# A two-layer expert kernel: the first routed block split in two, and the issue orders redrawn

### What is the reference?

```python
# layer 0: one expert for each sample
h = gelu(einsum('bsh,bhi->bsi', x, Wi[expert_of]) + bi[expert_of][:, None, :])
o = einsum('bsi,bih->bsh', h, Wo[expert_of]) + bo[expert_of][:, None, :]
r = o + x
x = layernorm(r, eps=1e-12) * gamma[expert_of][:, None, :] + beta[expert_of][:, None, :]
# layer 1: norm, norm over the time steps of a sample, FiLM by subject, top 2 of 8 experts per token
h = layernorm(x, eps=1e-5) * ln_g + ln_b
h_norm = (h - h.mean(1)) * rsqrt(h.var(1) + 1e-8)
g, b = split(mlp_of(subj_emb[subject_of]))            # two small MLPs of two layers
h = h_norm * (softplus(g) + 1e-8)[:, None, :] + b[:, None, :]
gates, idx = top_k(softmax(h_flat @ router_w), 2);  gates /= gates.sum(-1)
hid = relu(h_flat @ exp_w1[e] + exp_b1[e]);  out_e = hid @ exp_w2[e] + exp_b2[e]
return x + sum over the token's two experts of gate * out_e
```

### What does the change do?

The tiles are blocked as 2, 2, 4, 4, 4 in place of 4, 4, 4, 4. The helpers of a block (`square_time`, `var_time`, `root_time`, `film`, `route`, `choose`, `copy_rows`, `gates`, `rank`, `place_pairs`, `scatter`) work on as many tiles as the block has. The phases of layer 1 stay 9, 8 and 22 windows; the first now needs blocks 0, 1 and 2. The lists of all five engines are written anew.

```diff
-    C = 512
-    NB = N // C
-    SB = C // S
-    TB = C // P
+    TILES = (2, 2, 4, 4, 4)
+    NB, TB = len(TILES), max(TILES)
+    TILE_AT = [sum(TILES[:b]) for b in range(NB + 1)]
+    C, SB = TB * P, TB * SPT
...
+    FIRST = 3
+    PHASE_AT = [0] + [whole2(b) for b in range(FIRST, NB)] + [NW2]
+    assert PHASES == [9, 8, 22]
...
@@ load_pairs (sync)
-                    for b in ((0, 1), (2,), (3,))[PHASE_AT.index(w)]:
-                        sp.wait_ge(scattered[b], 16 * TB * K)
+                    for b in range(FIRST) if w == 0 else (PHASE_AT.index(w) + FIRST - 1,):
+                        sp.wait_ge(scattered[b], 16 * TILES[b] * K)
...
@@ root_time (gpsimd)
-                G_.tensor_tensor(root[:], root[:], minus_half[:], ALU.pow)
+                G_.tensor_tensor(root[:, 0:TILES[b] * SPT], root[:, 0:TILES[b] * SPT], minus_half[:, 0:TILES[b] * SPT], ALU.pow)
...
@@ gpsimd list, from root2(3) on
-            root_time(0)
-            root1(4)
-            root_time(1)
-            root2(4)
-            root1(5)
-            scatter(0, 0, 5)
-            root1(6)
-            root2(5)
-            scatter(0, 5, 8)
-            scatter(1, 0, 1)
-            root2(6)
-            scatter(1, 1, 4)
-            root1(7)
-            scatter(1, 4, 5)
-            root1(8)
-            root_time(2)
-            scatter(1, 5, 8)
...
+            root_time(0)
+            root2(2)
+            root1(3)
+            root_time(1)
+            root2(3)
+            scatter(0, 0, 3)
+            root1(4)
+            scatter(0, 3, 4)
+            root_time(2)
+            root1(5)
+            scatter(1, 0, 3)
+            root2(4)
+            scatter(1, 3, 4)
+            root1(6)
+            root2(5)
+            scatter(2, 0, 4)
+            root1(7)
+            scatter(2, 4, 8)
+            root1(8)
+            root_time(3)
...
@@ tensor list, from down(9) on
-            turn_z(3)
-            sort_film()
-            up(10)
-            up(11)
-            route(0)
-            down(10)
-            down(11)
-            rank(0)
-            up(12)
-            up(13)
-            down(12)
-            up(14)
-            down(13)
-            route(1)
-            up(15)
-            turn_z(4)
-            rank(1)
...
-            up(21)
-            route(2)
-            down(20)
-            rank(2)
-            turn_z(7)
-            down(21)
-            turn_pairs(0)
-            count_pairs(1)
...
+            route(0)
+            down(8)
+            turn_z(2)
+            rank(0)
+            up(10)
+            down(9)
+            route(1)
+            turn_z(3)
+            down(10)
+            up(11)
+            up(12)
+            down(11)
+            rank(1)
+            up(13)
+            down(12)
+            down(13)
+            up(14)
+            route(2)
+            up(15)
+            down(14)
+            rank(2)
...
+            up(21)
+            down(20)
+            down(21)
+            turn_pairs(0)
+            route(3)
+            turn_z(7)
+            up2(0)
+            turn_pairs(1)
+            rank(3)
...
-            down2(4)
-            turn_pairs(8)
-            route(3)
-            down2(5)
-            up2(7)
-            rank(3)
+            turn_pairs(7)
+            route(4)
+            down2(5)
+            up2(7)
+            turn_pairs(8)
+            rank(4)
```

More of the change, by code:

```diff
@@ L72, in build @@
     TRASH = 1 + K * N
[L76 to L79, removed]
+    whole2 = lambda blocks: -(-(K * TILE_AT[blocks] * P - E * (P - 1)) // P)
+    FIRST = 3
+    PHASE_AT = [0] + [whole2(b) for b in range(FIRST, NB)] + [NW2]
+    PHASES = [end - begin for begin, end in zip(PHASE_AT, PHASE_AT[1:])]
+    LAST = len(PHASES) - 1
+    assert PHASES == [9, 8, 22]
     pair_rows = nc.dram_tensor("pair_rows", [E * RS, ROW], F32, kind="Internal").ap()
@@ L97, in windows_for @@
         return most
-    whole = [windows_for((b + 1) * SB) for b in range(NB)]
-    assert whole == [4, 8, 14, NW]
+    whole = [windows_for(SPT * TILE_AT[b + 1]) for b in range(NB)]
+    assert whole == [2, 4, 8, 14] + [NW]
     with ExitStack() as ctx:
@@ L240, in build @@
         slot_f = sb("slot_f", [P, TB, K])
-        slot = sb("slot", [P, NB, TB * K], I32)
-        rows = sb("rows", [P, NB, TB, K, ROW])
+        slot = sb("slot", [P, TT * K], I32)
+        rows = sb("rows", [P, TT, K, ROW])
         counts = sb("counts", [P, 2, E])
@@ L318, in phase_of @@
         def phase_of(w):
-            return next(h for h in range(3) if w < PHASE_AT[h + 1])
+            return next(h for h in range(LAST + 1) if w < PHASE_AT[h + 1])
         def load_word2(engine, words, w):
@@ L419, in _ @@
             load_w2(2)
+            load_w2(3)
+            store_y(2)
             load_in_first(15)
-            load_w2(3)
             load_in_first(16)
-            load_w2(4)
             load_in_first(17)
+            load_in_first(18)
+            store_y(3)
             store_y(4)
-            load_in_first(18)
-            load_w2(5)
+            store_y(5)
             load_in_first(19)
             load_in_first(20)
+            load_w2(4)
+            store_y(6)
             load_in_first(21)
-            load_w2(6)
-            store_y(5)
+            load_w2(5)
             load_window(0)
             load_window(1)
-            load_w2(7)
+            load_pairs(0)
+            load_w2(6)
             load_window(2)
             load_window(3)
-            store_y(6)
-            load_window(4)
-            load_pairs(0)
+            load_w2(7)
             load_pairs(1)
             load_pairs(2)
+            load_window(4)
+            load_pairs(3)
             load_window(5)
-            load_pairs(3)
             load_pairs(4)
+            store_y(7)
+            store_y(8)
+            load_pairs(5)
             load_window(6)
             load_window(7)
+            load_pairs(6)
             load_window(8)
-            load_pairs(5)
-            load_pairs(6)
             load_pairs(7)
-            store_y(7)
+            store_y(9)
             load_pairs(8)
+            store_y(10)
             load_window(9)
@@ L457, in _ @@
             load_window(12)
-            store_y(8)
+            load_window(13)
             load_pairs(9)
@@ L574, in root_time @@
                 pool.wait_ge(s["time_var"], b + 1)
-                G_.tensor_tensor(root[:], root[:], minus_half[:], ALU.pow).then_inc(s["time_root"], 1)
+                G_.tensor_tensor(root[:, 0:TILES[b] * SPT], root[:, 0:TILES[b] * SPT], minus_half[:, 0:TILES[b] * SPT], ALU.pow).then_inc(s["time_root"], 1)
             def scatter(b, first, last):
@@ L586, in scatter @@
                     t, k = divmod(i, K)
-                    pool.indirect_dma_start(pair_rows, bass.IndirectOffsetOnAxis(slot[:, b, i:i + 1], 0),
-                                            rows[:, b, t, k, :], None).then_inc(scattered[b], 16)
+                    at = TILE_AT[b] * K + i
+                    pool.indirect_dma_start(pair_rows, bass.IndirectOffsetOnAxis(slot[:, at:at + 1], 0),
+                                            rows[:, TILE_AT[b] + t, k, :], None).then_inc(scattered[b], 16)
             def store_out(w):
@@ L775, in number_rows @@
                 own.join()
-                tiles = row_number[:].rearrange("p (b t) -> p b t", b=NB)
-                V.tensor_scalar(rows[:, :, :, 0, D], tiles, float(K), 1.0, ALU.mult, ALU.add).then_inc(s["rows_numbered"], 1)
-                V.tensor_scalar(rows[:, :, :, 1, D], tiles, float(K), 2.0, ALU.mult, ALU.add).then_inc(s["rows_numbered"], 1)
+                V.tensor_scalar(rows[:, :, 0, D], row_number[:], float(K), 1.0, ALU.mult, ALU.add).then_inc(s["rows_numbered"], 1)
+                V.tensor_scalar(rows[:, :, 1, D], row_number[:], float(K), 2.0, ALU.mult, ALU.add).then_inc(s["rows_numbered"], 1)
             def moments(p, src, st, mv, var, eps):
@@ L867, in choose @@
-                V.tensor_tensor(chosen[:, b % 2, 1:, :], hot[:, :, 0, :], hot[:, :, 1, :], ALU.add)\
+                own.link(V.tensor_tensor(hot[:, 0:n], iota_expert[:].unsqueeze(1).unsqueeze(1).to_broadcast([P, n, K, E]),
+                                         top_at[:, 0:n, 0:K].unsqueeze(3).to_broadcast([P, n, K, E]), ALU.is_equal))
+                V.tensor_tensor(chosen[:, b % 2, 1:1 + n, :], hot[:, 0:n, 0, :], hot[:, 0:n, 1, :], ALU.add)\
                     .then_inc(s["chosen_ready"], 1)
@@ L870, in place_pairs @@
             def place_pairs(b):
+                n, at = TILES[b], TILE_AT[b] * K
                 dve.wait_ge(s["rank_mm"], b + 1)
[L872 to L875, removed]
@@ L876, in place_pairs @@
-                V.tensor_reduce(chosen[:, (b + 1) % 2, 0, :], chosen[:, b % 2].rearrange("p t e -> p e t"), AX.X, ALU.add)\
+                rank = bank[7][:, 144:144 + n * E].rearrange("p (t e) -> p t e", e=E)
```

(173 more changed lines are left out.)

229 lines of the change are left out of this document (105 added, 124 removed).

### Where does the old version spend its time?

How to read it: one execution, slowest core, us unless ns; L and a number is a source line. 1 busy time by engine, 2 the same in 40 slices (tenths; PEclk the granted TensorE clock), 3 DMA queues, 4 the chain that set the end, 5 groups by cost and what they waited for, 6 DMA issues and landing times. The chain is left out here.

```text
span 214.2 us, 5190 instructions
## 1 busy us (share of the span) xinstructions
PE 166.6 (78%) x1298; PEld 157.7 (74%) x1298; DVE 126.9 (59%) x605; ACT 95.1 (44%) x308; POOL 111.1 (52%) x169
## 2 busy tenths in 40 slices
PE   7799999999956998698898900298999999989000
PEld 5679999999946987597797900298999999988000
DVE  5443798979938498898867710054445555545154
ACT  2129545568426256357655200246665566644000
POOL 8831224286747837847770777342554445555300
PEclk9999999999997699999999965579999999999655
DMA  3999966599820108358266544147687877261295
GB/s 76 218 264 334 319 186 185 177 252 321 263 85 28 51 16 237 131 119 235 60 157 176 153 124 135 38 121 181 183 225 208 224 229 216 76 215 47 51 372 203
DMA packets 32477, 36.90 MB, mean 172 GB/s; under 512 B 4376, under 2 KB 21680, under 8 KB 32320
## 3 DMA queue, kind: packets, MB, share of 16 engines
q1 hardware_dynamic: 28816, 29.13, 49.0%
q0 software_dynamic: 3136, 7.40, 10.5%
q10 hardware_dynamic: 496, 0.04, 0.2%
HBM read 28.84 MB, written 7.71 MB: 171 GB/s over the span
## 5 line engine op out<-in xcount | busy, mean ns | idle before, releaser
L1200 ACT ACTIVATE hidden<-bank,b_c 128x128 f32<-128x128 f32 x156 | 44.1, 371 | 48.3 <-PE bank L1489 21.8
L592 POOL DMA_INDIRECT o_rows<-weighted,dest x39 | 37.4, 958 | 35.4 <-DVE weighted L944 30.2
L1489 PE MATMUL bank<-h_t,win_w 128*128 128x128 f32 x312 | 42.3, 281 | 16.3 <-issue 14.0
L1489 PEld LDWEIGHTS bank<-h_t,win_w 128*128 128x128 f32 x312 | 38.6, 195 | 17.3 <-issue 15.2
L1504 PE MATMUL bank<-w_sb,hidden 128*128 x312 | 42.3, 282 | 0.7 <-issue 0.6
L587 POOL DMA_INDIRECT pair_rows<-rows,slot x32 | 31.8, 995 | 15.4 <-issue 9.3
L1504 PEld LDWEIGHTS bank<-w_sb,hidden 128*128 128x128 f32 x312 | 38.9, 196 | 1.3 <-issue 1.3
L1143 ACT ACTIVATE hidden<-bank,bi_c 128x128 f32<-128x128 f32 x88 | 24.4, 373 | 22.4 <-PE bank L1392 16.3
L941 DVE TENSOR_TENSOR biased<-bank,b_all 128x128 f32<-128x128 f32 x39 | 11.3, 290 | 24.7 <-PE bank L1504 15.4
L1392 PE MATMUL bank<-x_t,win_w 128*128 (+1 forms) x176 | 25.1, 294 | 0.5 <-issue 0.3
L1410 PE MATMUL bank<-wo_sb,hidden 128*128 x176 | 24.2, 282 | 1.0 <-ACT hidden L1143 1.0
(11 more groups left out here) (237 smaller groups left out, 233.1 us busy)
## 6 DMA issues: line engine op xcount, KB each, us to landing
win_w<-in_L_cond_exp_w_dram SPq DMA_DIRECT2D x39, 256.0 KB
win_w<-in_L_cond_Wi_dram SPq DMA_DIRECT2D x22, 256.0 KB
pairs<-pair_rows SPq DMA_DIRECT2D x39, 65.0 KB
wo_sb<-in_L_cond_Wo_dram SPq DMA_DIRECT2D x8, 256.0 KB, 5.3
w_sb<-in_L_cond_exp_w_dram SPq DMA_DIRECT2D x8, 256.0 KB
o_all<-o_rows SPq DMA_DIRECT2D x4, 512.0 KB, 5.2
y_rows<-y SPq DMA_DIRECT2D x11, 128.0 KB
o_all<-in_x_dram SPq DMA_DIRECT2D x4, 256.0 KB, 5.2
```

Of the source, the lines that this page charges most:

```text
L592: pool.indirect_dma_start(o_rows, bass.IndirectOffsetOnAxis(dest[:, w:w + 1], 0), weighted[:, w % OUTS, :], None).then_inc(o_stored[w % OU ...
L1200: A.activation(hidden[:, w % 3, ft * P:(ft + 1) * P], bank[w % 2][:, ft * P:(ft + 1) * P], ACT.Relu, bias=b1_flat[:, bass.ds(bias, FT)][:, ...
L1489: last = mm(bank[w % 2][:, ft * P:(ft + 1) * P], win_w[:, (NW + w) % RING, ft * P:(ft + 1) * P], h_t[:, w % 3, :], start=True, stop=True)
```

### What were the times without the change?

| | us |
|---|---|
| median of 3 runs | 219.45 (216.99 to 219.6) |
| the profiled execution's own time | 216.07 |
| its span | 214.2 |

### Did it help?

The edit cost 1.8% of the run time.

The changed kernel took 224.97 us (median of 10 runs, 221.91 to 227.69) against 219.53 us before, timed in turn on the same chip. Disturbed executions are left out of the ratio: 1.018, with an interval of 1.012 to 1.024. It is slower, and outside the range of the prediction.

A forecast was written before the change was run, and what follows sets the result against it. The prediction took TensorE to bound layer 0, with the last block's scatters setting the end. It summed 219.5 less 7, plus 2 for vector work, plus 2 given back, to 216.5 us, between 211 and 221.5.

The forecast's parts named there:

- the stop at the second block's rank: Layer 0: TensorE's 4.34 us wait for the second block's copies would mostly go; with the slow matmuls, 7 us at most.
- the slow matmuls behind it: Layer 0, three groups of eight behind the second block's route: about 2.8 us of slowness would go with the stop.
- 2 us for the extra block's vector work: Layer 0, on a nearly full engine: one more round of the block's small vector work costs an estimated 2 us.
- 2 us for the later route of tiles 8 to 11: End of layer 0: the new lists put this route behind the last down, which gives back 2 us.
- The split spreads GpSimd's stores: GpSimd in layer 0: first tiles are scattered earlier and stores spread; part of the 7 us at most, no size of its own.
- The 14 us stop: Ahead of the last phase: 13.99 us for the last block's scatters, landing and reload; it stays, as that block stays as large.
- The end moves by as much as the last block's scatters move: Last phase: the 22 windows and closing sum are left alone, so the end shifts exactly as the last block's scatters do.
- It ends slower, 223 us: Layer 0: longer vector engine and GpSimd lists set the pace, last block's route 3 us later; slower by over 2% had 0.20.

The follow-up runs named there:

- the kernel with three early stores: Changed kernel with GpSimd's stores of windows 0, 1 and 2 moved ahead of the last block's eight scatters: 219.95 us, 1.017 of the kernel before.
- the kernel spaced at 2.08 us: Changed kernel with a small GpSimd operation behind each scatter and each of the first 12 stores: 228.8 us, 1.056 of the kernel before.

### Why was the prediction wrong?

The forecast was 216.5 us, within 211 to 221.5; measured were 224.97 us, 1.8% (1.2 to 2.4%) over the kernel before. The main cause: the new GpSimd list issues five scatters without a break from 96.0 us, and meanwhile the completion of layer 0's last turned windows reached ScalarE 3.9 us late; the last block was routed at 113.7 in place of 110.8 us. With only the eight scatters of tiles 8 to 11 spaced apart, the kernel took 216.72 us, 0.990 of the kernel before in place of 1.018. Step by step:

- **Layer 0 gets shorter because the stop at the second block's rank goes, with the slow matmuls behind it, 7 us at most.** The stop of 4.34 us went, and the last `down` ended at 85.5 in place of 94.2 us, though about 4 us of that is only work moved behind it. What the stop was made of was read wrongly: it was mostly late completions, and not the block's copies. VectorE stood 3.37 us until 62.91 us for a `down` that had ended at 59.45 us, during a run of five transfers (55.64 to 61.8 us). With every transfer of the kernel before spaced to one in 1.56 us its rank waited 1.01 us.
- **The gain reaches the last block's scatters, less 2 us for the extra block's vector work and 2 us for the later route of tiles 8 to 11.** Wrong. The scatters were to start 3 us earlier and started 1.5 us later (119.4 against 117.9 us). VectorE was busy only 0.4 us more, a term put too high, but the route of tiles 8 to 11 came at 88.2 in place of 87.4 us: all 8.7 us were gone by then, and TensorE's lead turned into a wait of 2.5 us for the film. That block's root needs the first 14 windows through their norms; it started at 82.6 us, against 82.1 us before. Two runs of four transfers stood ahead of it: the turned rows it needs ended at 77.10 us, and ScalarE took them at 79.63 us, 2.5 us late, against 0.2 us late before the change (78.92 and 79.14 us). Spacing every transfer did not bring this root forward: its input was then ready at 81.3 us, but GpSimd came to it only at 83.5 us, behind its own spaced scatters. So GpSimd's list bounds this stretch as well, and no run separates the two.
- **The split spreads GpSimd's stores.** Wrong, and this step hid the main cause: the new list bunched them where it hurt. It put five scatters without a break from 96.0 to 102.2 us, just as the last two windows of layer 0 were turned (98.98 us). Before the change the first two scatters of that stretch (94.5 and 96.9 us) stood alone, with roots behind them; a run of four began at 99.5 us, and the completion of the last turned windows came out 2.6 us into it, 0.2 us behind their modelled end. In the changed kernel the operation behind the last turned windows started at 103.5 us, 3.9 us late, and the last block's root, film and route followed. With only the eight scatters of tiles 8 to 11 spaced by a 0.24 us operation each, which made GpSimd's own work longer, the route came at 108.1 in place of 113.7 us and the kernel took 216.72 us, 0.990 (0.982 to 0.998) of the kernel before in place of 1.018 (1.012 to 1.024). That is the cause of the measured loss; without it the changed kernel is at a small gain, and how much of that gain the same spacing would give the kernel before was not tried.
- **The 14 us stop is the last block's landing and reload, and the last 22 windows begin behind it at 137.95 us.** Wrong, and already to be seen in the trace before: the matmuls at 137.95 us are window 11's, of the second phase, whose rows TensorE had turned before the stop; window 17, the first that needs the last block, starts at 152.2 us. The stop is a hold by 15 indirect transfers issued without a break (completions 21.7 us behind the start at 117.9 us), and by 16 in the changed kernel (22.9 us from 119.4 us), since the one store that had stood ahead of the last block's scatters was moved behind them. With every scatter and store spaced to one in 1.56 us the stop disappears, and window 11 starts at 123.3 us: the changed kernel then took 210.31 us, 0.968 of the kernel before, and the kernel before, treated alike, 211.55 us, 0.973.
- **The end moves by as much as the last block's scatters move.** Wrong: these moved by 1.5 us, window 11 by 4.9 us, window 17 by 3.6 us and window 38 by 5.4 us. In the two profiled executions the last phase itself takes 43.2 in place of 41.4 us from its first window to its last, at a granted clock of 1.00 in both; why, no run settles.
- **It ends slower, 223 us, if the engines' longer lists bring the last block's route 3 us later.** The route came 2.9 us later and the time was near that, in part by luck: the path was not the engines' longer lists, but what GpSimd's transfers did to TensorE's completions.

The Trainium skill, page "SBUF — State Buffer", section "SBUF: two separate sides", states that engine ports and DMA ports are disjoint, so that a transfer and a compute operation cannot slow each other. For the matmuls themselves the trace agrees: a window's eight took 1.06 us at 123.1 us, inside the run of 16, as they do elsewhere. It is their completions that were seen up to 18 us late, and whoever prices such a run at nothing by that rule misses this.

What stays open: by which path the completions are held. The experiments show the condition (held at one transfer in 1.27 us, up to 2.7 us late at one in 1.56 us, not held at one in 2.08 us), the duration (until about 2 us behind the last issue, or 3 to 4 us with 13 and more transfers) and the cure, not the mechanism; whether GpSimd's issuing or the moving of the data does it, and what lets single completions through, is not shown. Whether the run of 15 or 16 could be cut with less than a spacer behind every transfer was not tried.

### What carries over to other kernels?

When an engine's idle time ends "remote" or "issue" and its input was ready long before, look at what another engine does until just then; here the long ones ended 2 to 4 us behind the last issue of a run of GpSimd's indirect transfers (103.5 and 142.2 us against 101.2 and 138.4 us). Break such runs up, with work that GpSimd has to do anyway or with a short filler, and place them away from the matmuls whose results the critical path waits for. Before pricing a stop as a data wait, count which unit of work stands behind it: if it does not need the late data, the stop is something else.

### What did the runs show of the hardware?

- Indirect transfers of 128 rows of 512 or 520 bytes are issued one each 1.27 us in a run, and in the runs of four and more of the kernels before and after the packets of a transfer end 1.9 to 3.4 us behind its issue. Most of TensorE's semaphore increments of that time are seen together, 1.7 to 2.2 us behind the last issue of runs of 4 and 5 and 3.2 to 4.1 us behind that of runs of 13 to 16, up to 18 us behind the modelled ends. Some come out inside a run, as at about 128.2 us in the run of 16, and at 101.7 us in a run of five (97.4 to 103.6 us) of the kernel with three early stores. VectorE's own chain of small operations went on meanwhile (121 to 125 us in the changed kernel).
- In the same stretch (122.2 to 129.4 us) several of SyncE's register instructions, which take about 0.03 us elsewhere, took 0.70 us each in the trace.
- A filler of 0.24 us behind each transfer, one transfer in 1.56 us, leaves completions at most 2.7 us late in the two kernels that had it; at one in 2.08 us none was used more than 0.8 us late, but GpSimd then falls behind the windows, which TensorE makes in 1.89 us each.
- Each long hold also costs clock. In the kernel spaced at 2.08 us the granted clock was 1.00 between 160 and 171 us and 0.50 between 176 and 188 us: 2.4 and 1.2 GHz. Between 171 and 176 us, in the hold, TensorE was busy 0.54 us. The eight matmuls of a window took 1.06 and 2.08 us there. The Trainium skill, page "TensorE: Matmul & The Clock Gate", section "Part 1: The HAM clock gate", gives 1.2 GHz for an array that has been idle; the trace agrees.
